# Between two graph layers: first loads issued elsewhere and earlier, first masks unpacked in halves, the last block's rest moved

## The chip, the cores and the metric

One core of one Trainium2 chip. The metric is the device time of one launch in microseconds, the median of several runs. The engines are called TensorE (PE in the profile), VectorE (DVE), ScalarE (ACT), GpSimd (POOL) and SyncE (SP); "ACTq" and "SPq" are the DMA issues from ScalarE's and SyncE's queues.

## The reference

```python
# x: 10000 x 128, adj: 10000 x 10000 (sparse in value, dense in storage), all fp32
h  = item_feat @ W_item.T + b_item
b  = x @ W_user.T + b_user
x1 = layernorm(x + relu(adj @ h + b))
Wh = x1 @ W
e  = leaky_relu(Wh @ a[:128] + (Wh @ a[128:]).T, 0.2)       # 10000 x 10000
att = softmax(where(adj > 0, e, -9e15), axis=1)
out = layernorm(x1 + elu(att @ Wh))
```

## The kernel before

The kernel has two stages. Layer 1 goes over 20 blocks of 512 rows (the last, block 19 or NB, has 272). A block is cut into 10 chunks of 8 steps (the last of 7), 79 steps in all, and a step contracts 128 of the 10000 columns. VectorE turns the raw adjacency into `adj_t`, TensorE contracts it with `h`, ScalarE makes 0/1 masks of it (`mask_out`), and VectorE packs eight steps' masks into bits in three operations (`pack1`, `pack2`, `pack3`); the bits go to `mask_dram`. The rest of a block (ReLU, residual, layernorm statistics, two scores per row, the normed rows `x1`, their sum) runs one block later, between the chunks. A score pair per row, t (of the column side) and s (of the row side), goes to `t_dram` and `s_dram`, and `x1` to `x1_dram`. A running maximum of t is kept.

Layer 2 goes over 10 super blocks of 1024 rows, again with 79 steps. For a step VectorE makes the weights `prob = max(f, c) * mask` (L848): f is the exponential of the capped row scores (`f_row`), c a column per step made from t (`c_col`), and the masks come from an unpack of a chunk's bits into the two buffers of `unpacked` (L781), called within the chunk before. `prob` has 8 slots, so VectorE can be 8 steps ahead. TensorE contracts them with `awh`, the right factors: x1 rows times `ab_col`, made by ScalarE in groups of 4 steps (`right_factors`), which TensorE waits for in the first super block. In the first super block the loads, the t columns (`t_blocks`, turned into `t_cols`, then `columns` and `ab_columns`) and the right factors are made in parts, so that it can start early.

There is no scheduler: every engine's order is the order of its program, with semaphores counted, and a wait holds up all that stands behind it on its engine or queue. Between the layers the order on VectorE is: residual of block 19, rest of the packing, statistics and scores of block 19, the maximum of t over all partitions (TensorE turns the column `t_part`, VectorE takes the top, TensorE broadcasts it), the t columns, three `shift` values, the cap of the first 1024 row scores, `ab_columns(0)`, then the rest of block 19 (`normed`, `pack3`, `summed`), and the first unpack. SyncE's order is: masks of super blocks 0 and 1, right factors' rows for steps 0 to 31, t columns for steps 0 to 63, first row scores, rows for steps 32 to 63, x1 for the residual, and the rest. S1 is 64, Q is 32, SPC is 8, NB is 19, NC is 10.

Of the kernel before, what the change touches and what calls it, by code (L numbers as in the profile page):

```python
# [27 lines left out]
def resnorm_two_graph_layers(nc, x, adj, item, w_item, b_item, w_user, b_user, w_att, a_att, out):  # L28
# [28 lines left out]
    assert NC % 2 == 0 and NB % 2 == 1 and UPB % RAW == 0 and 0 < DUP < P and TG > HG and NK == NC  # L57
    assert TAIL == 2 * P + 16 and S1 % SG == 0 and BASE[3] + S1 * Q <= NB * IB

    def steps_of(c):  # L60
        return SPC if c < NC - 1 else LS

    with ExitStack() as ctx:
# [198 lines left out]
        def is_first(k):  # L262
            return isinstance(k, int) and k == 0
# [38 lines left out]
        def _(sp):  # L302
# [56 lines left out]
            def load_t(part):  # L359
                lo, hi = (0, S1) if part == 0 else (S1, STEPS)  # L360
                for a in range(A):
                    src = t_dram[:, BASE[a] + lo * Q:BASE[a] + hi * Q].rearrange("o (s j) -> (o s) j", j=Q)
                    if part == 0:
                        src = src.rearrange("(b s) j -> s b j", s=Q)
                        dst = t_blocks[a * Q:(a + 1) * Q, 0:S1].rearrange("p (b j) -> p b j", j=Q)
                    else:
                        dst = t_blocks[a * Q:a * Q + hi - lo, S1:S1 + Q]
                    sp.dma_start(dst, src).then_inc(t_loaded[part], 16)

# [10 lines left out]
            load_mask(0, 0)  # L380
            load_mask(1, 1)
            sp.wait_ge(x1_stored_dram, 16 * NB)
            sp.wait_ge(half_turned, last + 2 * 6)
            load_right(0)
            sp.wait_ge(t_stored_dram, 16 * NB)
            sp.wait_ge(s_stored_dram, 16 * NB)
            load_t(0)
            sp.wait_ge(half_turned, last + 2 * 8)
            sp.dma_start(f_row[:, 0:SB], s_dram[:, 0:SB].to_broadcast([P, SB])).then_inc(s_loaded[0], 16)
            load_right(1)  # L390
# [186 lines left out]
        def _(dve):  # L577
# [155 lines left out]

            blocks(dve, transposes)
            residual(NB, TAIL)
            pack2(NB, NC - 2, TW)
            pack3(NB, NC - 2, TW)
            row_stats1(NB, TAIL)
            scores(NB, TAIL)
            dve.wait_ge(t_max_taken, NB + 1)  # L740
            nc.vector.reduce_max(t_part[:, :], t_max[:, :], AX_X).then_inc(top_partial, 1)
            pack1(NB, NC - 1, TW)
            dve.wait_ge(top_turned, 1)
            nc.vector.reduce_max(t_top[:, :], ps_top[0:1, 0:P], AX_X).then_inc(top_found, 1)
            pack2(NB, NC - 1, TW)
            dve.wait_ge(t_loaded[0], 16 * A)
            nc.vector.transpose(t_cols[:, 0:S1], t_blocks[:, 0:S1]).then_inc(t_cols_made, 1)
            dve.wait_ge(top_broadcast, 1)
# [10 lines left out]
            def ab_columns(part):  # L759
                lo, hi = (0, S1) if part == 0 else (S1, STEPS)  # L760
                dve.wait_ge(columns_made, part + 1)
                nc.vector.tensor_tensor(ab_col[:, lo:hi], a_col[:, lo:hi], bit_inv[:, lo:hi], ALU.mult).then_inc(ab_made, 1)
# [4 lines left out]
            ab_columns(0)  # L767
            normed(NB, TAIL)
            pack3(NB, NC - 1, TW)
            summed(NB, TAIL)  # L770

            def unpack(k, par, width, c):
                w = width // 4
                n = steps_of(c)
                if c == 0:
                    dve.wait_ge(mask_loaded[par], (k + 1) * 16 if par == 1 else (k + 2) * 16)
                if is_first(k) and c == 0:
                    dve.wait_ge(chunk_contracted, NC * (NB + 1))
                if not (is_first(k) and c < 2):
                    dve.wait_ge(weights_made, k * STEPS + ((c - 1) * SPC if c > 0 else -LS))  # L780
                nc.vector.tensor_tensor(unpacked[:, c % 2, 0:n, 0:w], packed_in[:, par, c, None, 0:w].to_broadcast([P, n, w]),  # L781
                                        bit_of[:, 0:n, None].to_broadcast([P, n, w]), ALU.bitwise_and).then_inc(mask_unpacked, 1)

# [48 lines left out]
            def layer2(k, par, width, first):  # L832
                if first:
                    unpack(0, 0, SB, 0)
                    dve.wait_ge(mask_made, NC * (NB + 1))
                dve.wait_ge(f_ready, k + 1)
                for c in range(NC):
                    if first and c == 8:
                        dve.wait_ge(columns_made, 2)
                    dve.wait_ge(mask_unpacked, k * NC + c + 1)  # L840
                    for n in range(steps_of(c)):
# [9 lines left out]
                        if n == 2:  # L851
                            if c < NC - 1:
                                unpack(k, par, width, c + 1)
                            elif not (isinstance(k, int) and k == NK - 1):
                                unpack(k + 1, 1 - par, KW if isinstance(k, int) and k == NK - 2 else SB, 0)
                    if first and c == 2:
                        dve.wait_ge(t_loaded[1], 16 * A)
                        nc.vector.transpose(t_cols[:, S1:S1 + Q], t_blocks[:, S1:S1 + Q]).then_inc(t_cols_made, 1)
                    if first and c == 4:
                        ab_columns(1)  # L860
# [62 lines left out]
        def _(act):  # L923
# [68 lines left out]
            def layer1(k, par, width, first, nxt=IB):  # L992
                for c in range(NC):
                    if c % 2 == 1:
                        loads_ahead(k, c, nxt)
                    mask_chunk(k, c, width)
                    if not first:
                        if c == 0:
                            relu(k - 1, 1 - par, IB)
                        if c == 1:  # L1000
                            store_masks(k - 1, 1)
                        if c == 4:
                            deviations(k - 1, IB)
                        if c == 6:
                            x1_stored(k - 1)
                        if c == 8:
                            scores_out(k - 1)
                    if c == HC + 1:
                        store_masks(k, 0)

            layer1(0, 0, IB, True)
# [13 lines left out]
            def columns(part):  # L1025
                lo, hi = (0, S1) if part == 0 else (S1, STEPS)
                act.wait_ge(t_cols_made, part + 1)
# [20 lines left out]
            act.wait_ge(awh_loaded[0], 16 * A)  # L1048
            right_factors(0, SG)
            x1_stored(NB)  # L1050
            scores_out(NB)
            store_masks(NB, 1)
            right_factors(SG, S1 // 2)
            act.wait_ge(awh_loaded[1], 16 * A)
            right_factors(S1 // 2, S1)
            columns(1)
            act.wait_ge(x1_sum_product, 1)
            nc.scalar.activation(x_mean[:, :], ps_top[:, 0:P], ACT.Copy, scale=1.0 / N).then_inc(x1_mean_made, 1)
            act.wait_ge(wh_mean_product, 1)
            nc.scalar.copy(wh_mean[:, :], ps_top[:, 2 * P:2 * P + D]).then_inc(wh_mean_ready, 1)  # L1060
            act.wait_ge(ab_made, 2)
            act.wait_ge(awh_loaded[2], 16 * A)
# [99 lines left out]
```

## Time and profile before

| | us |
|---|---|
| median of 3 runs | 2799.47 (2798.51 to 2801.46) |
| profiled execution | 2799.53 |
| its span in the profile | 2797.5 |
| TensorE busy | 2746.7 (98%) |
| VectorE busy | 2439.3 (87%) |
| ScalarE busy | 889.2 (32%) |

The profile is of one execution on the chip. Times in its views count from the start of the span. An engine is busy while an instruction of it runs; a wait is put down to what released it. A matmul of 512 fp32 columns shows as two instructions. A group's mean can mix shapes. Layer 1 ends and layer 2 begins at about half of the span.

### The profile page before, as it was taken

The numbers are of one execution on the slowest core, as the hardware profiler recorded it, in microseconds if no ns is written. First come the engines' busy times: TensorE is split into PE (matmuls) and PEld (weight loads), VectorE is DVE, ScalarE is ACT, GpSimd is POOL, SyncE is SP. The second block draws the span as 40 slices with busy tenths as digits, with TensorE's granted clock in tenths as the row PEclk, the third lists the DMA queues.
The fourth block names the chain that finished last, engine by engine and source line by source line (L and its number), as shares of the span: only waits on it lengthen the run. The fifth ranks groups of instructions, "written<-read, shape, count | busy, mean of one in ns | idle before, by whom it ended". The sixth has DMA issues, their size and how long they took to land.

```text
span 2797.5 us, 22810 instructions
## 1 busy us (share of the span) xinstructions
PE 2746.7 (98%) x6955; PEld 1280.3 (46%) x6955; DVE 2439.3 (87%) x2654; ACT 889.2 (32%) x710; POOL 3.5 (0%) x33
## 2 busy tenths in 40 slices
PE   7999999999999999999989999999999999999997
PEld 5444444444444444444544444444444444444454
DVE  3888888888888888888889898989898989898987
ACT  2555555555555555555550010101010101010111
POOL 0000000000000000000000000000000000000000
PEclk9999999999999999999999999999999999999999
DMA  9999999999999999999880000000000101010000
GB/s 237 323 312 326 306 313 315 315 315 313 315 314 318 312 317 311 316 312 324 257 227 0 19 16 19 15 19 15 19 25 9 34 0 34 0 34 0 15 8 13
DMA packets 340292, 468.18 MB, mean 167 GB/s; under 512 B 57880, under 2 KB 174856, under 8 KB 340104
## 3 DMA queue, kind: packets, MB, share of 16 engines
q1 hardware_dynamic: 202008, 239.32, 29.7%
q10 hardware_dynamic: 138224, 228.15, 26.9%
q8 instruction: 26, 0.43, 0.1%
q14 instruction: 34, 0.28, 0.0%
HBM read 443.85 MB, written 23.55 MB: 167 GB/s over the span
## 4 chain that ended last, share of the span: by engine, by line
PE 96%; DMA 2%; DVE 1%; ACTq 0%; issue 0%; ACT 0%; SPq 0%; DVEq 0%
PE bank L512 46%; PE bank L552 24%; PE bank L553 23%; DMA area_r<-in_adj_dram 1%; PE bank L510 1%; PE bank L490 1%; PE bank L540 1%; DMA area_p<-in_L_gnn_item_feat_dram 1%; DVE adj_t L596 0%; ACTq L291 0%; PE bank L466 0%; DMA area_r<-s_scratch 0%; PE bank L458 0%; DMA b_user_col<-in_L_gnn_b_user_dram 0%; DMA s_scratch<-ts_row 0%
## 5 line engine op out<-in xcount | busy, mean ns | idle before, releaser
L512 PE MATMUL bank<-adj_t,area_h 128*128 128x512 f32 (+1 forms) x3160 | 1335.4, 583 | 3.5 <-DVE adj_t L596 3.5
L596 DVE STREAM_TRANSPOSE adj_t<-area_r 128x2048 f32<-128x2048 f32 (+3 forms) x400 | 892.5, 2231 | 177.4 <-PE bank L512 89.9
L848 DVE SCALAR_TENSOR_TENSOR adj_t<-area_r,c_col,area_h 128x1024 f32<-128x1024 uint8 (+2 forms) x790 | 954.1, 1256 | 104.5 <-PE bank L553 103.5
L512 PEld LDWEIGHTS bank<-adj_t,area_h 128*128 128x128 f32 x3160 | 597.8, 190 | 718.3 <-issue 707.3
L950 ACT ACTIVATE mask_out<-adj_t 128x4096 uint8<-128x4096 f32 (+1 forms) x200 | 699.9, 3501 | 648.8 <-DVE packing L670 371.5
L552 PE MATMUL bank<-adj_t,area_r 128*128 128x512 f32 x1580 | 807.8, 593 | 9.2 <-DVE adj_t L848 9.2
L553 PE MATMUL bank<-adj_t,area_r 128*128 128x512 f32 (+1 forms) x1580 | 775.9, 573 | 0.0
L553 PEld LDWEIGHTS bank<-adj_t,area_r 128*128 128x128 f32 x1580 | 300.5, 190 | 378.4 <-issue 378.4
L552 PEld LDWEIGHTS bank<-adj_t,area_r 128*128 128x128 f32 x1580 | 299.6, 190 | 351.3 <-issue 333.5
L781 DVE TENSOR_TENSOR area_h<-area_p,bit_of 128x2048 uint32<-128x2048 uint32 (+1 forms) x100 | 220.9, 2209 | 0.0
L1072 ACT COPY area_h<-bank 128x512 f32<-128x512 f32 x10 | 5.9, 586 | 469.1 <-PE bank L553 469.1
L670 DVE SCALAR_TENSOR_TENSOR packing<-mask_out 128x512 uint32<-128x512 uint32 (+1 forms) x200 | 134.0, 670 | 1.9 <-ACT mask_out L950 1.9
L1090 ACT ACTIVATE area_h<-area_h,den 128x128 f32<-128x128 f32 x72 | 22.0, 388 | 168.4 <-DVE area_h L800 168.4
L676 DVE SCALAR_TENSOR_TENSOR packing<-packing 128x256 uint32<-128x256 uint32 (+1 forms) x200 | 75.4, 377 | 0.0
L1098 ACT ACT_TABLE_LOAD x9 | 11.5, 1283 | 149.8 <-DVE mv L821 149.8
L1104 ACT ACTIVATE area_s<-area_h,mean_r,rstd_o 128x128 f32<-128x128 f32 x72 | 28.7, 480 | 95.8 <-DVE mean_r L829 95.8
L685 DVE SCALAR_TENSOR_TENSOR packed<-packing 128x128 uint32<-128x128 uint32 (+1 forms) x200 | 49.4, 247 | 0.0
L1081 ACT COPY den<-bank 128x3 f32<-128x3 f32 (+1 forms) x27 | 2.6, 170 | 112.2 <-PE bank L540 112.2
L696 DVE TENSOR_TENSOR area_h<-bank,b_item_row 128x512 f32<-128x512 f32 (+1 forms) x20 | 12.6, 674 | 25.5 <-PE bank L466 25.5
L1035 ACT ACT_TABLE_LOAD x8 | 10.3, 1283 | 58.1 <-DVE area_r L757 56.1
L650 DVE TENSOR_SCALAR area_s<-bank,mv,rstd_o 128x128 f32<-128x128 f32 (+1 forms) x79 | 27.0, 404 | 1.3 <-issue 0.5
L466 PE MATMUL bank<-w_t,area_p 128*128 128x128 f32 x158 | 23.3, 312 | 3.1 <-ACT area_p L940 3.1
(121 smaller groups left out, 465.0 us busy)
## 6 DMA issues: line engine op xcount, KB each, us to landing
area_r<-in_adj_dram SPq DMA_DIRECT2D x312, 512.0 KB, 10.0
area_r<-in_adj_dram ACTq DMA_DIRECT2D x312, 512.0 KB, 10.6
area_r<-in_adj_dram SPq DMA_DIRECT2D x78, 480.0 KB, 8.8
area_r<-in_adj_dram ACTq DMA_DIRECT2D x78, 480.0 KB, 8.6
mask_scratch<-packed ACTq DMA_DIRECT2D x40, 320.0 KB, 9.4
area_p<-mask_scratch SPq DMA_DIRECT2D x20, 640.0 KB, 6.1
x_scratch<-area_s ACTq DMA_DIRECT2D x20, 256.0 KB, 8.6
area_h<-x_scratch SPq DMA_DIRECT2D x10, 512.0 KB, 4.0
```

What stands on the lines that cost most here:

```text
L490: mm = nc.tensor.matmul(ps_z[t // 2][0:m, (t % 2) * TZ:(t % 2 + 1) * TZ], yz[:, t * P:t * P + m], z_right[:, :], start=True, stop=True)
L512: mm = nc.tensor.matmul(acc1[par][:, 0:live], h[:, c * SPC + s, :], adj_t[:, c % 2, s * width:s * width + live], start=(c == 0 and s == 0) ...
L552: nc.tensor.matmul(acc2[par][0][:, 0:IB], awh[:, b, :], prob[:, slot, 0:IB], start=b == 0, stop=b == STEPS - 1)
L553: nc.tensor.matmul(acc2[par][1][:, 0:width - IB], awh[:, b, :], prob[:, slot, IB:width], start=b == 0, stop=b == STEPS - 1).then_inc(step_ ...
L596: nc.vector.transpose(dst, src).then_inc(half_turned, 1)
L670: nc.vector.scalar_tensor_tensor(out=packs[:, 0:4, 0:w], in0=m[:, 0:4, :], scalar=4, in1=m[:, 4:8, :], op0=ALU.logical_shift_left, op1=ALU ...
L676: nc.vector.scalar_tensor_tensor(out=packs[:, 4:6, 0:w], in0=packs[:, 0:2, 0:w], scalar=2, in1=packs[:, 2:4, 0:w], op0=ALU.logical_shift_l ...
L685: nc.vector.scalar_tensor_tensor(out=packed[:, c // HC, at:at + w], in0=packs[:, 4, 0:w], scalar=1, in1=packs[:, 5, 0:w], op0=ALU.logical_ ...
L781: nc.vector.tensor_tensor(unpacked[:, c % 2, 0:n, 0:w], packed_in[:, par, c, None, 0:w].to_broadcast([P, n, w]), bit_of[:, 0:n, None].to_b ...
L848: nc.vector.scalar_tensor_tensor(out=prob[:, n, 0:width], in0=lhs, scalar=c_col[:, b:b + 1], in1=unpacked[:, c % 2, n, 0:width // 4].bitca ...
L950: nc.scalar.activation(mask_out[:, c % 2, 0:w], adj_t[:, c % 2, 0:w], ACT.Sign).then_inc(mask_made, 1)
L1104: last = nc.scalar.activation(o_out[0:m, t, :], quot[0:m, t * D:(t + 1) * D], ACT.Identity, bias=mean_r[0:m, t:t + 1], scale=rstd_o[0:m, t ...
```

## The change

- The load of the first 1024 row scores (`f_row[:, 0:SB]`) is no longer issued by SyncE behind the t columns, but by ScalarE in its chunk 7 of block 19, with a wait for the scores of blocks 0 to 16 only.
- The first part of the t columns holds 32 steps instead of 64, is loaded from blocks 0 to 16 only, and stands on SyncE's queue ahead of the right factors. The second part holds the other 47, in eight DMAs instead of four, and is turned after chunk 1 instead of 2; its `ab_columns` come after chunk 2 instead of 4.
- The first unpack is made in two halves of 4 steps: one behind block 19's residual, one behind `ab_columns(0)`.
- The last packing, `normed` and `summed` of block 19 move behind chunk 0 of layer 2.
- ScalarE makes the right factors of all 32 first steps before it sends block 19's scores, x1 and masks; then the second `columns`; the other factors follow.

```diff
@@ SyncE @@
             def load_t(part):
-                lo, hi = (0, S1) if part == 0 else (S1, STEPS)
-                for a in range(A):
-                    src = t_dram[:, BASE[a] + lo * Q:BASE[a] + hi * Q].rearrange("o (s j) -> (o s) j", j=Q)
...
+                for lo in ((0,) if part == 0 else (Q, 2 * Q)):
+                    n = min(STEPS, lo + Q) - lo
+                    for a in range(A):
+                        src = t_dram[:, BASE[a] + lo * Q:BASE[a] + (lo + n) * Q].rearrange("o (s j) -> (o s) j", j=Q)
+                        sp.dma_start(t_blocks[a * Q:a * Q + n, lo:lo + Q], src).then_inc(t_loaded[part], 16)
...
             load_mask(1, 1)
+            sp.wait_ge(t_stored_dram, 16 * (NB - 2))
+            load_t(0)
             sp.wait_ge(x1_stored_dram, 16 * NB)
             sp.wait_ge(half_turned, last + 2 * 6)
             load_right(0)
-            sp.wait_ge(t_stored_dram, 16 * NB)
-            sp.wait_ge(s_stored_dram, 16 * NB)
-            load_t(0)
             sp.wait_ge(half_turned, last + 2 * 8)
-            sp.dma_start(f_row[:, 0:SB], s_dram[:, 0:SB].to_broadcast([P, SB])).then_inc(s_loaded[0], 16)
             load_right(1)
@@ VectorE, behind the last block @@
             residual(NB, TAIL)
-            pack2(NB, NC - 2, TW)
-            pack3(NB, NC - 2, TW)
+            unpack(0, 0, SB, 0, (0, SPC // 2))
             row_stats1(NB, TAIL)
             scores(NB, TAIL)
             dve.wait_ge(t_max_taken, NB + 1)
             nc.vector.reduce_max(t_part[:, :], t_max[:, :], AX_X).then_inc(top_partial, 1)
-            pack1(NB, NC - 1, TW)
+            dve.wait_ge(t_loaded[0], 16 * A)
+            nc.vector.transpose(t_cols[:, 0:Q], t_blocks[:, 0:Q]).then_inc(t_cols_made, 1)
             dve.wait_ge(top_turned, 1)
             nc.vector.reduce_max(t_top[:, :], ps_top[0:1, 0:P], AX_X).then_inc(top_found, 1)
-            pack2(NB, NC - 1, TW)
-            dve.wait_ge(t_loaded[0], 16 * A)
-            nc.vector.transpose(t_cols[:, 0:S1], t_blocks[:, 0:S1]).then_inc(t_cols_made, 1)
             dve.wait_ge(top_broadcast, 1)
...
             capped(0)
             dve.wait_ge(constants_made, 9)
             ab_columns(0)
-            normed(NB, TAIL)
-            pack3(NB, NC - 1, TW)
-            summed(NB, TAIL)
+            unpack(0, 0, SB, 0, (SPC // 2, SPC))
@@ VectorE, layer2 @@
                 if first:
-                    unpack(0, 0, SB, 0)
                     dve.wait_ge(mask_made, NC * (NB + 1))
...
+                    if first and c == 0:
+                        normed(NB, TAIL)
+                        pack2(NB, NC - 2, TW)
+                        pack3(NB, NC - 2, TW)
+                        pack1(NB, NC - 1, TW)
+                        pack2(NB, NC - 1, TW)
+                        pack3(NB, NC - 1, TW)
+                        summed(NB, TAIL)
+                    if first and c == 1:
+                        dve.wait_ge(t_loaded[1], 16 * 2 * A)
+                        nc.vector.transpose(t_cols[:, Q:3 * Q], t_blocks[:, Q:3 * Q]).then_inc(t_cols_made, 1)
                     if first and c == 2:
-                        dve.wait_ge(t_loaded[1], 16 * A)
-                        nc.vector.transpose(t_cols[:, S1:S1 + Q], t_blocks[:, S1:S1 + Q]).then_inc(t_cols_made, 1)
-                    if first and c == 4:
                         ab_columns(1)
@@ ScalarE, layer1 @@
+                    if isinstance(k, int) and k == NB and c == 7:
+                        act.wait_ge(half_turned, k * HALVES + 2 * 8)
+                        act.wait_ge(s_stored_dram, 16 * (NB - 2))
+                        act.dma_start(f_row[:, 0:SB], s_dram[:, 0:SB].to_broadcast([P, SB])).then_inc(s_loaded[0], 16)
@@ ScalarE, between the layers @@
             f_part(0)
             act.wait_ge(ab_made, 1)
             act.wait_ge(awh_loaded[0], 16 * A)
-            right_factors(0, SG)
+            right_factors(0, Q)
+            scores_out(NB)
             x1_stored(NB)
-            scores_out(NB)
             store_masks(NB, 1)
-            right_factors(SG, S1 // 2)
+            columns(1)
+            act.wait_ge(ab_made, 2)
             act.wait_ge(awh_loaded[1], 16 * A)
-            right_factors(S1 // 2, S1)
-            columns(1)
+            right_factors(Q, S1)
...
-            act.wait_ge(ab_made, 2)
             act.wait_ge(awh_loaded[2], 16 * A)
             right_factors(S1, STEPS)
```

`unpack` gains an argument for the steps, and counts `mask_unpacked` up only with the last of a chunk; `columns` and `ab_columns` use Q in place of S1 as the border of their two parts.

## Rows read from the trace of the kernel before

**Rows 1.** The page: the span, and TensorE's busy time, share and instructions.
```profile
span 2797.5 us, 22810 instructions
...
PE 2746.7 (98%) x6955; PEld 1280.3 (46%) x6955; DVE 2439.3 (87%) x2654; ACT 889.2 (32%) x710; POOL 3.5 (0%) x33
```

**Rows 2.** Timeline, TensorE alone: start us, length us, instructions, [idle before <-releaser].
```profile
1426.96 0.58 PE L532 MATMUL bank<-t_top,ones 1*128 1x1 f32 x2 [0.37 <-DVE t_top L744]
1427.47 0.38 PE L498 MATMUL bank<-z_right,ts_col 128*8 128x128 f32 x1
1437.10 2.04 PE L552 MATMUL bank<-adj_t,area_r 128*128 128x512 f32 x2 [9.25 <-DVE adj_t L848]
```

**Rows 3.** The chain that ended last, around the border: start us, length us, what.
```profile
1416.72 4.82 DMA s_scratch<-ts_row
...
1424.09 6.62 DMA area_r<-s_scratch
```

**Rows 4.** Timeline, VectorE alone, same stretch.
```profile
1422.71 0.30 DVE L676 SCALAR_TENSOR_TENSOR packing<-packing 128x144 uint32<-128x144 uint32 x1
...
1423.93 0.68 DVE L616 BATCH_NORM_STATS2 stats<-bank 128x6 f32<-128x128 f32 x3 [0.65 <-PE bank L490]
...
1426.18 0.45 DVE L670 SCALAR_TENSOR_TENSOR packing<-mask_out 128x288 uint32<-128x288 uint32 x1
...
1429.46 0.14 DVE L752 TENSOR_SCALAR shift<-bank 128x1 f32<-128x1 f32 x1
1430.81 0.75 DVE L757 TENSOR_SCALAR area_r<-area_r,shift 128x1024 f32<-128x1024 f32 x1 [1.21 <-DMA area_r<-s_scratch]
...
1431.62 1.03 DVE L650 TENSOR_SCALAR area_s<-bank,mv,rstd_o 128x128 f32<-128x128 f32 x3
...
1433.25 2.27 DVE L781 TENSOR_TENSOR area_h<-area_p,bit_of 128x2048 uint32<-128x2048 uint32 x1
1435.67 3.67 DVE L848 SCALAR_TENSOR_TENSOR adj_t<-area_r,c_col,area_h 128x1024 f32<-128x1024 f32 x3
...
1441.46 9.65 DVE L848 SCALAR_TENSOR_TENSOR adj_t<-area_r,c_col,area_h 128x1024 f32<-128x1024 f32 x8
```

**Rows 5.** Timeline, ScalarE and its DMA issues (ACTq).
```profile
1431.60 1.15 ACT L1035 ACTIVATE area_r<-area_r,shift 128x1024 f32<-128x1024 f32 x1 [1.38 <-DVE area_r L757]
...
1434.18 0.26 ACTq L989 DMA_DIRECT2D t_scratch<-ts_row  x1
...
1437.12 1.27 ACT L1041 ACTIVATE area_r<-area_r,ab_col 128x127 f32<-128x127 f32 x4
```

**Rows 6.** Timeline, SyncE's DMA issues; length is the queue's issuing time.
```profile
1402.27 6.34 SPq L351 DMA_DIRECT2D area_p<-mask_scratch  x4
1412.72 6.90 SPq L374 DMA_DIRECT2D area_r<-x_scratch  x4
1421.60 2.44 SPq L368 DMA_DIRECT2D t_blocks<-t_scratch  x4
...
1439.28 1.68 SPq L368 DMA_DIRECT2D t_blocks<-t_scratch  x4
```

**Rows 7.** Groups by line and form, VectorE, layer 2: count | busy us, mean ns | idle before.
```profile
L781 DVE TENSOR_TENSOR area_h<-area_p,bit_of 128x2048 uint32<-128x2048 uint32 x80 | 182.8, 2285 | 0.0
...
L781 DVE TENSOR_TENSOR area_h<-area_p,bit_of 128x1372 uint32<-128x1372 uint32 x1 | 1.6, 1582 | 0.0
```

**Rows 8.** Stretches: us, busy us (instructions) by engine, granted clock (1.00 is full), DMA share, GB/s.
```profile
1426.00:1427.00 1.00, 0.31 (x2) 0.12 (x2) 0.96 (x6) 0.85 (x2) 0.00 (x0) 0.87 0.99 203
...
1437.10:1440.52 3.42, 3.42 (x4) 1.48 (x5) 3.42 (x3) 3.42 (x15) 0.00 (x0) 0.52 1.15 281
1440.52:1443.96 3.44, 3.44 (x10) 1.52 (x9) 3.44 (x4) 3.44 (x15) 0.00 (x0) 1.00 0.62 178
```

**Rows 9.** DMA issues between 1380 and 1460 us: KB each, median us to landing.
```profile
area_r<-s_scratch SPq DMA_DIRECT2D x1, 512.0 KB, 6.6
...
t_blocks<-t_scratch SPq DMA_DIRECT2D x4, 8.0 KB, 3.8
```

More of the change, by code:

```diff
@@ L57, in resnorm_two_graph_layers @@
     assert NC % 2 == 0 and NB % 2 == 1 and UPB % RAW == 0 and 0 < DUP < P and TG > HG and NK == NC
-    assert TAIL == 2 * P + 16 and S1 % SG == 0 and BASE[3] + S1 * Q <= NB * IB
+    assert TAIL == 2 * P + 16 and S1 % SG == 0 and BASE[3] + S1 * Q <= NB * IB and BASE[3] + Q * Q <= (NB - 2) * IB
     def steps_of(c):
@@ L359, in load_t @@
             def load_t(part):
-                lo, hi = (0, S1) if part == 0 else (S1, STEPS)
-                for a in range(A):
-                    src = t_dram[:, BASE[a] + lo * Q:BASE[a] + hi * Q].rearrange("o (s j) -> (o s) j", j=Q)
[L363 to L368, printed above, removed]
+                for lo in ((0,) if part == 0 else (Q, 2 * Q)):
[3 more added lines that the diff above has]
+                        sp.dma_start(t_blocks[a * Q:a * Q + n, lo:lo + Q], src).then_inc(t_loaded[part], 16)
             def load_right(part):
@@ L734, in _, with unpack @@
             blocks(dve, transposes)
+            def unpack(k, par, width, c, steps=None):
+                w = width // 4
+                lo, hi = steps or (0, steps_of(c))
+                n = hi - lo
+                if c == 0:
+                    dve.wait_ge(mask_loaded[par], (k + 1) * 16 if par == 1 else (k + 2) * 16)
+                if is_first(k) and c == 0:
+                    dve.wait_ge(chunk_contracted, NC * (NB + 1))
+                if not (is_first(k) and c < 2):
+                    dve.wait_ge(weights_made, k * STEPS + ((c - 1) * SPC if c > 0 else -LS))
+                done = nc.vector.tensor_tensor(unpacked[:, c % 2, lo:hi, 0:w], packed_in[:, par, c, None, 0:w].to_broadcast([P, n, w]),
+                                               bit_of[:, lo:hi, None].to_broadcast([P, n, w]), ALU.bitwise_and)
+                if hi == steps_of(c):
+                    done.then_inc(mask_unpacked, 1)
             residual(NB, TAIL)
-            pack2(NB, NC - 2, TW)
-            pack3(NB, NC - 2, TW)
+            unpack(0, 0, SB, 0, (0, SPC // 2))
             row_stats1(NB, TAIL)
@@ L759, in ab_columns @@
             def ab_columns(part):
-                lo, hi = (0, S1) if part == 0 else (S1, STEPS)
+                lo, hi = (0, Q) if part == 0 else (Q, STEPS)
                 dve.wait_ge(columns_made, part + 1)
@@ L767, in _ @@
             ab_columns(0)
-            normed(NB, TAIL)
-            pack3(NB, NC - 1, TW)
-            summed(NB, TAIL)
[L772 to L782, printed above, removed]
+            unpack(0, 0, SB, 0, (SPC // 2, SPC))
             def quotient(k, width):
@@ L837, in layer2 @@
                 for c in range(NC):
-                    if first and c == 8:
+                    if first and c == Q // SPC:
                         dve.wait_ge(columns_made, 2)
@@ L1025, in columns @@
             def columns(part):
-                lo, hi = (0, S1) if part == 0 else (S1, STEPS)
+                lo, hi = (0, Q) if part == 0 else (Q, STEPS)
                 act.wait_ge(t_cols_made, part + 1)
```

## The prediction, made before the changed kernel was run

> **What bounds the kernel now.** I read the page first: TensorE is busy for 2746.7 of 2797.5 us [rows 1]. With 98% there, only its idle time and its slow time can be won, and the page puts both at the two ends and around 1430 us. TensorE's own timeline shows the place: its last small matmul ends at about 1427.8, and then it is idle for 9.25 us until VectorE's first weights of the second layer are there, at 1437.10 [rows 2]. After that a step (four matmul instructions) takes 1.72 us, two of them in 3.44 us, at the full clock [rows 8]. VectorE needs 1.20 us for a step's weights (8 in 9.65 us) and 2.2 us for an unpack once in eight steps [rows 4, 7], 1.47 us a step in all, so in the whole second layer TensorE is the bound. Whatever makes its first matmul earlier makes the end earlier by the same, unless a new wait eats it. The change touches only this stretch.
>
> The chain of waits says why 1437.10: the store of the row scores of block 18 takes 4.82 us from 1416.72, SyncE waits for it before it issues the t loads and, behind them, the load of the first row scores, and this load (1424.09) lands 6.62 us later, at 1430.71 [rows 3]. On VectorE's timeline the cap of the row scores starts at 1430.81, though the shifts it needs were ready at 1429.60; behind it stand 1.63 us of the last block's rest and a whole unpack of 2.27 us, before the first weights at 1435.67 [rows 4]. TensorE starts 1.43 us after these (1437.10 less 1435.67).
>
> **The change, step by step.**
>
> 1. First half of the unpack, between the residual and the statistics. The page has no unpack of 4 steps (1024 words). 2048 words take 2285 ns and 1372 take 1582 ns [rows 7]: 1.04 ns a word, so 1024 take about 1.22 us. VectorE is free for it at 1422.71, where pack2 starts now, and the statistics start at 1423.93, as TensorE's z rows are ready [rows 4]. 1.22 us in a hole of 1.22 us: cost 0 to 0.1 us. Its masks are issued from 1402.27 to 1408.61 [rows 6]; with a landing as long as the row scores' 6.6 us [rows 9] the last is there at about 1415. The chain up to t_part is unchanged otherwise.
>
> 2. The transpose of 32 t columns takes the place of pack1 (0.45 us at 1426.18) ahead of the search for the top, which waits for TensorE anyway. The t loads now need only blocks 0 to 16 and stand behind the masks on SyncE's queue: from 1408.61, four issues; they took 2.44 us before, so until about 1411, and the next wait on that queue, for block 18's x1, lasts until 1412.72 as it does now [rows 6]. So nothing behind them is later, and the second part of the right factors is issued some 5 us earlier than now. The t blocks have 16 us to land. Cost 0. This takes away the wait that held the shifts back: TensorE's broadcast of the top ends at 1427.54 [rows 2], the last shift now ends at 1429.60. Three shifts in a row take about 0.25 us (0.14 us each, overlapping), so they are made at about 1427.83: 1.77 us earlier.
>
> 3. The first row scores are issued on ScalarE's queue when chunk 7 is turned, about 1411, instead of at 1424.09. They have 17 us where 6.6 us are enough today, among the same right-factor traffic [rows 9]. The issue itself takes some 0.4 us of ScalarE's queue between two mask chunks, where ScalarE is idle. So the cap starts behind the shifts, at 1427.9 instead of 1430.81, and ends at 1428.65.
>
> 4. From there: VectorE's ab columns and the second half of the unpack. Now the step from the cap's start to that of the last block's rest is 1431.62 - 1430.81 = 0.81 us [rows 4]. So the half starts at 1428.7 and ends at 1429.9. ScalarE in parallel: its exponential starts as the cap ends and takes 1.15 us [rows 5], until 1429.8, just inside. From the end of the unpack to the first weights there are now 0.15 us (1433.25 + 2.27 to 1435.67). First weights at 1430.05, first matmul 1.43 us later, at 1431.5. ScalarE's first group of right factors (1.27 us and a copy) [rows 5] is ready at about 1431.1, just before. **TensorE starts 1437.1 - 1431.5 = 5.6 us earlier.**
>
> In terms: 1.63 us of the last block's rest leave the chain, half of the unpack leaves it (2.27 - 1.22 = 1.05), and the cap starts 2.9 us earlier: 5.6 us.
>
> 5. What is late next. The rest of the last block is paid after chunk 0 (8 steps). Its cost: 1.63 us, plus pack2 0.30, pack3 no more than that, pack1 0.45 and pack2 0.30 [rows 4]: 3.0 us. Before, VectorE was far ahead. Now, counting from the first weights (S): the weights of step 11, behind a second unpack, are made at S + 11 x 1.20 + 2 x 2.20 + 3.0 + 1.28 + 0.15 = S + 22.0. TensorE wants step 11 at S + 1.43 + 11 x 1.717 + X = S + 20.3 + X, where X is what it lost at the start. So X can't be less than about 1.7 us. By coincidence that is what the clock costs now: the first step takes 3.42 us instead of 1.72 us, at granted 0.52 (the level of 1.2 GHz) [rows 8]. With the same clock loss, the rest of the block costs 0; if the clock came back sooner, VectorE would hold TensorE instead. Bounds of this term: 0 and, with 1 us of more bubbles, 1 us. From step 12 on VectorE gains 2 us on each chunk.
>
> 6. ScalarE's order. After eight groups of right factors (about 1.27 us each [rows 5], until 1440) it sends the last scores, the last x1 (ready about 1443), masks, and then waits for the remaining t columns. The scores' store to the t loads' issue takes 5.1 us now (1434.18 to 1439.28) [rows 5, 6], so 1445.3; eight issues of 0.42 us (1.68 us for 4) [rows 6] and 3.8 us to land [rows 9]: 1452.5. VectorE asks for them at the end of chunk 1, S + 26.6 = 1456.6. Columns and ab columns are done after chunk 2, by about 1472; TensorE needs group 8 (step 32) at 1433 + 32 x 1.72 = 1488. 14 us of margin: cost 0. Without that cover each us later than 1488 would cost a us.
>
> **The clock.** The profile shows the clock fall to half between 1426 and 1427 (0.87 in that us), and TensorE's first step of layer 2 at half rate [rows 8]. In the changed kernel it has still fallen by the restart. That is 3.42 us of work at 1.2 GHz, 1.7 us lost. No row shows a restart after a shorter pause of this kind, so I keep both ends open: the loss may be smaller, 1.0 say (then the 1.7 of point 5 binds), or, if as much again is waited for, up to 3.4. The likely value stays 1.7, with some weight above it.
> The Trainium skill, "TensorE: Matmul & The Clock Gate", section "What's actually happening", says that the activity count runs freely and does not start anew with the kernel, so that the moment of the rise varies from run to run. By that the loss of 1.7 us in this one execution is a sample and no constant, and the sum could come out about a us smaller; one profile can't show it.
>
> **Sum.** 5.6 us earlier start; less 0.1 for point 1, less some 0.3 for clock and bubbles, mean of what is open: 5.2 us. The profiled execution took 2799.53 us (span 2797.5 and 2.0 around it), the median of the runs is 2799.47, so the same base serves: 2799.5 - 5.2 = 2794.3 us, 0.19% less. What a measurement here can tell from no change is 0.2%, 5.6 us: the forecast lies right at it, a little inside.
>
> **Rivals.**
> - Full gain, with nothing lost: the start is 5.6 to 6 us earlier (a shift or a semaphore step quicker than my rows) and the clock loss is as before. 2793.2 to 2793.9. Speaks for it: nearly every term is a difference of rows. Chance 0.36. My forecast's own case (4.2 to 5.6 us gained): 0.42.
> - Clock or rest bites: TensorE restarts and runs at 1.2 GHz for longer than 3.4 us, or VectorE's deferred rest holds steps 8 and 11 for more than reckoned. 1.1 to 1.7 us given back: about 2795.5. The rows have one such restart, with 1.7 us lost. Chance 0.12. (The free count of the page named above is the rule behind it.)
> - The load does not get early: ScalarE's queue shares the engines with 2 MB of right factors from 1412.72, and the row scores land no sooner than now. Then the cap stays at 1430.8 and only the rest and half the unpack leave the chain: 2.7 us, 2796.8. Against: 17 us of time for 512 KB. Chance 0.06.
> - Slower: the remaining t columns come so late that VectorE stands at the end of chunk 1, with TensorE behind. Their loads now hang on ScalarE's eight groups and a store. VectorE must make step 16 by about 1460.5; 1452.5 is the reckoned landing, so it decides from 9 us later on, and past 11 us more, a landing after 1471, the kernel would be over 0.2% slower, at 2805 or more. Chance 0.04.
>
> **How the numbers follow.** Faster by over 0.2%: the first rival and a little of noise, 0.38. Within: 0.57. Slower by over 0.2%: 0.05 with what I have not thought of. The range: from 2792.3 (full gain, quicker chain and the spread of the medians) to 2797.5 (the load not early), which leaves out the slower case and the tails.
>
> **What would show it.** In the changed profile: the first second-layer matmul at 1431.5 (the base case); the shifts at 1427.8; the cap right behind them and not released by a DMA; two unpacks of about 1.22 us; the half-clock stretch after the restart of 3.4 us; no wait of TensorE on VectorE's weights over 0.5 us around steps 8 and 11 (about 1446 and 1452); the t columns' transpose at about 1457 without a DMA wait. Wrong it would be if TensorE waited in the first super block for weights or right factors, or if layer 1's last block itself ran differently with the loads that now fall into it.

## The result, and the profile after

The changed kernel takes 2795.16 us (median of 17 runs, 2793.57 to 2797.78), the one before 2799.51 us (17 runs, 2798.28 to 2803.58): ratio 0.9983, 95% interval 0.9975 to 0.9990. The medians differ by 4.35 us, 0.16%, which is inside the 0.2% that tells a change from none here. I had forecast 2794.3 us and "within 0.2%" as the likeliest. The profiled execution took 2795.10 us.

The page: span and engines. It is 4.5 us shorter than in [rows 1], with the same busy time.
```profile
span 2793.0 us, 22816 instructions
...
PE 2746.6 (98%) x6955; PEld 1280.5 (46%) x6955; DVE 2439.0 (87%) x2655; ACT 889.0 (32%) x710; POOL 3.5 (0%) x33
```

TensorE's timeline between the layers (compare [rows 2]). The idle time before its first second-layer matmul is 3.62 us in place of 9.25.
```profile
1427.62 0.58 PE L527 MATMUL bank<-t_top,ones 1*128 1x1 f32 x2 [0.37 <-DVE t_top L754]
1428.14 0.38 PE L493 MATMUL bank<-z_right,ts_col 128*8 128x128 f32 x1
1432.13 2.04 PE L547 MATMUL bank<-adj_t,area_r 128*128 128x512 f32 x2 [3.62 <-DVE adj_t L840]
```

VectorE's timeline (compare [rows 4]). Every number must be read from the start of the last block's residual, because layer 1 itself ended 0.56 us later in this execution: 1422.91, against 1422.35 before.
```profile
1422.91 0.44 DVE L595 TENSOR_TENSOR area_s<-area_s 128x272 f32<-128x272 f32 x1 [4.46 <-ACT area_s L969]
1423.27 1.22 DVE L740 TENSOR_TENSOR area_h<-area_p,bit_of 128x1024 uint32<-128x1024 uint32 x1
1424.49 0.68 DVE L611 BATCH_NORM_STATS2 stats<-bank 128x6 f32<-128x128 f32 x3
...
1428.24 0.16 DVE L757 TENSOR_SCALAR shift<-bank 128x1 f32<-128x1 f32 x1 [0.67 <-PE bank L527]
...
1428.57 0.75 DVE L764 TENSOR_SCALAR area_r<-area_r,shift 128x1024 f32<-128x1024 f32 x1
1429.24 0.18 DVE L769 TENSOR_TENSOR ab_col<-a_col,bit_inv 128x32 f32<-128x32 f32 x1
1429.34 1.22 DVE L740 TENSOR_TENSOR area_h<-area_p,bit_of 128x1024 uint32<-128x1024 uint32 x1
1430.70 3.67 DVE L840 SCALAR_TENSOR_TENSOR adj_t<-area_r,c_col,area_h 128x1024 f32<-128x1024 f32 x3
...
1442.48 1.03 DVE L645 TENSOR_SCALAR area_s<-bank,mv,rstd_o 128x128 f32<-128x128 f32 x3
...
1445.42 3.66 DVE L840 SCALAR_TENSOR_TENSOR adj_t<-area_r,c_col,area_h 128x1024 f32<-128x1024 f32 x3
1449.01 2.27 DVE L740 TENSOR_TENSOR area_h<-area_p,bit_of 128x2048 uint32<-128x2048 uint32 x1
1451.21 6.05 DVE L840 SCALAR_TENSOR_TENSOR adj_t<-area_r,c_col,area_h 128x1024 f32<-128x1024 f32 x5
1457.19 0.23 DVE L859 STREAM_TRANSPOSE t_cols<-t_blocks 128x64 f32<-128x64 f32 x1
```
To be seen: the first half of the unpack fills the hole before the statistics, which start 1.58 us after the residual as before; the shifts now wait for TensorE's broadcast and no longer for a load; the cap follows them with no wait on a DMA; the moved rest of the block lies between 1442.48 and 1445.42; and the late t columns' transpose at 1457.19 waits for nothing.

The DMA issues of ScalarE and SyncE (compare [rows 5, 6]).
```profile
1411.47 0.37 ACTq L1014 DMA_DIRECT2D area_r<-s_scratch  x1
...
1440.76 0.26 ACTq L990 DMA_DIRECT2D t_scratch<-ts_row  x1
```
```profile
1402.83 5.89 SPq L351 DMA_DIRECT2D area_p<-mask_scratch  x4
1408.77 3.58 SPq L364 DMA_DIRECT2D t_blocks<-t_scratch  x4
1412.95 19.05 SPq L370 DMA_DIRECT2D area_r<-x_scratch  x8
...
1441.95 3.52 SPq L364 DMA_DIRECT2D t_blocks<-t_scratch  x8
```

Stretches around the restart, the granted clock third from the end (compare [rows 8]). TensorE works at 1.2 GHz until some 4 us after its restart, longer than the 3.4 us before.
```profile
1432.13:1435.68 3.55, 3.55 (x5) 1.47 (x6) 3.55 (x3) 3.55 (x15) 0.00 (x0) 0.50 1.21 210
1435.68:1437.70 2.02, 2.02 (x5) 0.90 (x4) 2.02 (x3) 2.02 (x9) 0.00 (x0) 0.85 1.20 199
1437.70:1441.13 3.43, 3.43 (x9) 1.52 (x8) 3.43 (x4) 3.03 (x13) 0.00 (x0) 1.00 0.67 121
```

**Two measures.** From here on I use two lengths of each profile. The *border* runs from the start of the last block's residual on VectorE to the first second-layer matmul. The *start-up loss* is the start of step 12 less that of step 0, less 12 x 1.717 us, the pace at the full clock. Before: border 14.75 us, loss 1.71. After: 9.22 and 2.14. So the span's 4.5 us are 5.53 of the border, less 0.43 of loss, less the 0.56 us that layer 1 ended later. What follows step 12 is constant: the span less the first matmul's start less the loss is 1358.7 us in twelve of the thirteen profiles of this study (the other is e7).

### The profile page after: what moved, and what is told of

Its sections match the earlier page's. It is cut to its first block, busy times and chain, and to the rows that moved or that the text cites. A ratio compares the mean times of both kernels' runs of the same rounds, so it can differ in the third digit from the quotient of the medians.

```text
span 2793.0 us, 22816 instructions
## 1 busy us (share of the span) xinstructions
PE 2746.6 (98%) x6955; PEld 1280.5 (46%) x6955; DVE 2439.0 (87%) x2655; ACT 889.0 (32%) x710; POOL 3.5 (0%) x33
## 4 chain that ended last, share of the span: by engine, by line
PE 95%; DMA 2%; DVE 1%; SPq 0%; ACT 0%; issue 0%; ACTq 0%; DVEq 0%
PE bank L507 45%; PE bank L547 24%; PE bank L548 23%; DMA area_r<-in_adj_dram 1%; DMA area_p<-in_L_gnn_item_feat_dram 1%; PE bank L505 1%; PE bank L485 1%; PE bank L535 1%; DVE adj_t L591 1%; PE bank L461 0%; PE bank L453 0%; DMA b_user_col<-in_L_gnn_b_user_dram 0%; SPq L291 0%; ACTq L291 0%; DVE area_h L740 0%
## 5 line engine op out<-in xcount | busy, mean ns | idle before, releaser
L740 DVE TENSOR_TENSOR area_h<-area_p,bit_of 128x2048 uint32<-128x2048 uint32 (+4 forms) x101 | 220.9, 2187 | 0.0
L1040 ACT ACT_TABLE_LOAD x8 | 10.3, 1283 | 58.1 <-DVE area_r L764 56.1
L1046 ACT ACTIVATE area_r<-area_r,ab_col 128x127 f32<-128x127 f32 x79 | 24.9, 390 | 11.3 <-DVE ab_col L769 11.3
```

The costliest lines, as they stand in the source:

```text
L740: done = nc.vector.tensor_tensor(unpacked[:, c % 2, lo:hi, 0:w], packed_in[:, par, c, None, 0:w].to_broadcast([P, n, w]), bit_of[:, lo:hi, ...
```

## The experiments

Every row is read from one profiled execution; e9 and e10 were also timed several times beside the kernel before. The results come first. "Gain" is by how much border plus loss is less than the 16.46 us before.

| | border us | loss us | gain us | span us |
|---|---|---|---|---|
| before | 14.75 | 1.71 | | 2797.5 |
| changed | 9.22 | 2.14 | 5.1 | 2793.0 |
| e1 early loads alone | 11.91 | 2.18 | 2.4 | 2795.4 |
| e2 unpack whole | 10.16 | 2.44 | 3.9 | 2793.9 |
| e3 rest on the chain | 12.15 | 2.78 | 1.5 | 2794.9 |
| e4 row scores on SyncE | 11.61 | 1.65 | 3.2 | 2796.5 |
| e5 clock kept | 9.06 | 1.48 | 5.9 | 2791.8 |
| e6 clock kept, rest later | 9.11 | 0.44 | 6.9 | 2794.5 |
| e7 t columns late | 9.21 | 2.46 | | 2800.5 |
| e8 rest later | 8.90 | 1.74 | 5.8 | 2792.2 |
| e9 e6, unpack later | 9.32 | 0.10 | 7.0 | 2790.1 |
| e10 changed again | 9.11 | 2.71 | 4.6 | 2794.7 |
| e11 before, clock kept | 14.65 | 0.65 | 1.2 | 2796.1 |

**e1, the early loads alone.** The unpack and the last block's rest as before (all diffs are against the changed kernel, but for e11):
```diff
-            unpack(0, 0, SB, 0, (0, SPC // 2))
+            pack2(NB, NC - 2, TW); pack3(NB, NC - 2, TW)
...
             nc.vector.reduce_max(t_part[:, :], t_max[:, :], AX_X).then_inc(top_partial, 1)
+            pack1(NB, NC - 1, TW)
...
             nc.vector.reduce_max(t_top[:, :], ps_top[0:1, 0:P], AX_X).then_inc(top_found, 1)
+            pack2(NB, NC - 1, TW)
...
-            unpack(0, 0, SB, 0, (SPC // 2, SPC))
+            normed(NB, TAIL); pack3(NB, NC - 1, TW); summed(NB, TAIL)
+            unpack(0, 0, SB, 0)
```


> The changed kernel with its early loads, but with the first unpack whole and the last block's packing, normed rows and sum where they were before. I measure the border: from the start of the last block's residual on VectorE to the first matmul of layer 2. Before: 1437.10 - 1422.35 = 14.75 us; changed: 1432.13 - 1422.91 = 9.22 us. My theory (the loads give 2.9 us, the halved unpack 1.05, the moved rest 1.6): the cap starts 5.7 us after the residual, as in the changed kernel, and from there it is 4.86 + 1.43 us as before: border 11.9 to 12.0 us. Rival (the loads are worth nothing by themselves, since VectorE has the work to do anyway): 13.5 us or more.


The first matmul starts 11.91 us after the residual at 1422.60:
```profile
1434.51 2.05 PE L547 MATMUL bank<-adj_t,area_r 128*128 128x512 f32 x2 [6.31 <-DVE adj_t L846]
```
The loads are worth 2.84 us by themselves, as reckoned. The rival falls.

**e2, the unpack whole.**
```diff
-            unpack(0, 0, SB, 0, (0, SPC // 2))
...
-            unpack(0, 0, SB, 0, (SPC // 2, SPC))
+            unpack(0, 0, SB, 0)
```


> The changed kernel with the first unpack whole, behind the ab columns; nothing else differs. Theory: half of the unpack was hidden in a hole and comes back onto the chain, 2.27 - 1.22 = 1.05 us: border 10.3 us instead of 9.22. Rival (the first half delays the statistics and gives nothing): border 9.2 us.


Border 10.16 us, 0.94 more than changed. The half is worth about 1 us. The cap started 0.14 us sooner here (5.52 us after the residual, 5.66 in the changed kernel); with that taken out it is 1.08, where 1.05 was reckoned.

**e3, the rest of the block on the chain.**
```diff
             ab_columns(0)
+            normed(NB, TAIL)
+            pack2(NB, NC - 2, TW); pack3(NB, NC - 2, TW)
+            pack1(NB, NC - 1, TW); pack2(NB, NC - 1, TW); pack3(NB, NC - 1, TW)
+            summed(NB, TAIL)
             unpack(0, 0, SB, 0, (SPC // 2, SPC))
```


> The changed kernel with all that was moved behind chunk 0 (normed rows, packing of chunks 8 and 9, sum) put between the ab columns and the second half of the unpack. Theory: it costs its own length, 3.0 us: border 12.2 us. The loss at half clock after the restart is then the only one (first matmul to the start of step 2: 5.1 to 5.6 us; 3.43 at full clock), and VectorE is nowhere late. Rival (ScalarE's exponential and right factors would have held the start anyway): border under 11.5 us.


Border 12.15 us (the residual starts at 1421.29), 2.93 more than changed: the rest costs its own length.
```profile
1433.44 2.05 PE L547 MATMUL bank<-adj_t,area_r 128*128 128x512 f32 x2 [6.55 <-DVE adj_t L847]
```
The loss was 2.78 us, the largest of all, with no wait on VectorE behind the first matmul, so but for 0.1 us of the first step it is the clock's. From the first matmul to the start of step 2 it took 6.22 us, more than the 5.1 to 5.6 that I had forecast.

**e4, the first row scores on SyncE's queue.**
```diff
             sp.wait_ge(half_turned, last + 2 * 8)
+            sp.wait_ge(s_stored_dram, 16 * (NB - 2))
+            sp.dma_start(f_row[:, 0:SB], s_dram[:, 0:SB].to_broadcast([P, SB])).then_inc(s_loaded[0], 16)
             load_right(1)
```


> The changed kernel with the load of the first row scores back on SyncE's queue, between the two loads of right factors, but waiting only for the scores of blocks 0 to 16. Theory (what made it late was the wait for block 18's scores, not the queue): issued at about 1420, 6.6 to 8.3 us to land, 1426.6 to 1428.3, so the cap still starts behind the shifts and the border is 9.2 to 9.5 us. Rival (ScalarE's queue was needed): the cap is released by this DMA at 1430 or later, border 10.7 us or more.


The rival was right. Border 11.61 us; the cap waits for the load. SyncE's timeline, the load's landing and the cap:
```profile
1414.73 7.33 SPq L370 DMA_DIRECT2D area_r<-x_scratch  x4
1422.16 2.35 SPq L386 DMA_DIRECT2D area_r<-s_scratch  x1
```
```profile
area_r<-s_scratch SPq DMA_DIRECT2D x1, 512.0 KB, 10.3
```
```profile
1432.56 0.75 DVE L766 TENSOR_SCALAR area_r<-area_r,shift 128x1024 f32<-128x1024 f32 x1 [2.53 <-DMA area_r<-s_scratch]
```
The four loads before it hold the queue for 7.33 us, its own issue takes 2.35 us (0.37 on ScalarE's queue), and it lands 10.3 us after the start of its issue, behind 2 MB on the same queue. In the changed kernel, on ScalarE's queue and issued before those 2 MB, it lands after 8.3:
```profile
area_r<-s_scratch ACTq DMA_DIRECT2D x1, 512.0 KB, 8.3
```
So of the loads' 2.84 us this place on SyncE's queue gives back 2.39. It shows that the load must not stand behind the first right factors' rows. It doesn't show that it needs another queue: a load issued by SyncE ahead of those rows was not tried. The Trainium skill, "DMA: Bandwidth & Descriptors", section "Queues, rings and completion order", says that each issuing engine has its own ring on every DMA engine, consumed in order, and that a DMA engine goes round between the queues it has work for. These runs don't contradict it and don't show it: on ScalarE's queue the load was issued at 1411.47, 1.5 us before the first right factors' rows at 1412.95, so it was no late comer.

**e5, the clock kept up.** Matmuls of a constant into a bank that nobody reads:
```diff
+            def keep_busy(n):
+                for _ in range(n):
+                    nc.tensor.matmul(banks[6][:, 0:P], ones[:, :], ones[:, :], start=True, stop=True)
+            keep_busy(3)
             z_rows(NB, TAIL)
+            keep_busy(8)
             pe.wait_ge(top_partial, 1)
...
+            keep_busy(1)
             pe.wait_ge(top_found, 1)
...
             scores_back(NB)
+            keep_busy(15)
```


> The changed kernel with 27 matmuls of a constant (128 columns, into a bank that nobody reads) laid into TensorE's waits between the layers: 3 before the z rows, 8 behind them, 1 before the top, 15 before layer 2. They compute nothing that is used. I measure the start-up loss: the start of step 12 less that of step 0, less 12 x 1.717 us. Changed kernel: about 2.1 us, all of it from the clock. Theory: the clock stays at its full level, the border is 9.0 to 9.2 us, and the loss goes down to 1.6 us only, since VectorE's moved rest then holds step 11 (its weights are made 20.5 us after the first matmul); TensorE shows waits on VectorE's weights of 1.6 us in all around steps 8 and 11. Rival (the rest of the block isn't a floor): loss under 0.5 us and no such wait. Rival (clock falls all the same): loss of 2 us or more.


The clock stayed at its full level, here in the stretch up to the restart:
```profile
1428.00:1432.00 4.00, 3.48 (x29) 3.22 (x29) 3.86 (x5) 3.39 (x10) 0.00 (x0) 1.00 1.21 210
```
The loss went to 1.48 us (forecast 1.6). What is left are waits on VectorE's weights, 0.4 us at step 3 (behind the second unpack, which I had not reckoned) and 1.0 us at steps 8 and 11, where I had forecast 1.6. The first step is 0.1 us long of itself. Steps 8 and 11 on TensorE:
```profile
1446.19 1.10 PE L555 MATMUL bank<-adj_t,area_r 128*128 128x512 f32 x2 [0.16 <-DVE adj_t L848]
...
1451.89 1.13 PE L555 MATMUL bank<-adj_t,area_r 128*128 128x512 f32 x2 [0.31 <-DVE adj_t L848]
```
The waits shown (0.47 us) are shorter than the loss, because the ends of matmuls are modelled and overlap the wait; the starts tell it: 1445.01 to 1446.19 is 1.18 us where 0.86 is the pace, 1450.56 to 1451.89 is 1.33.

A new limit shows at the restart. TensorE waits for ScalarE's first group of right factors there, no longer for VectorE, and ScalarE waits for the load of their rows:
```profile
1430.22 1.27 ACT L1054 ACTIVATE area_r<-area_r,ab_col 128x127 f32<-128x127 f32 x4 [0.36 <-DMA area_r<-x_scratch]
```
So the cap, which the faster turn and broadcast brought from 5.66 to 5.35 us after the residual, made the border only 0.16 us shorter. In e6 and e9 this wait is 0.42 and 0.61 us.

**e6, the rest later too.** The same, and the last block's rest behind chunk 1:
```diff
-                    if first and c == 0:
-                        normed(NB, TAIL)
...
                     if first and c == 1:
                         dve.wait_ge(t_loaded[1], 16 * 2 * A)
                         nc.vector.transpose(t_cols[:, Q:3 * Q], t_blocks[:, Q:3 * Q]).then_inc(t_cols_made, 1)
+                        normed(NB, TAIL)
...
```


> The same with the last block's rest moved once more, from behind chunk 0 to behind chunk 1 (after the transpose of the t columns). Theory: the weights of step 11 are 3.0 us earlier, those of steps 16 and 19 just in time; loss 0 to 0.4 us, border 9.0 to 9.2: about 2 us less than the changed kernel in this stretch, and no late load further on. Rival (something else paces the first steps, ScalarE's right factors or x1 loads): loss stays over 1.2 us or a new wait shows up later in the super block.


Loss 0.44 us, 0.1 of it in the first step and the rest at step 3. The waits at 8 and 11 are gone, and no new one came. The span is long all the same (2794.5), since layer 1 ended 3.4 us later in this execution; the gain in the table leaves that out.

**e7, the t columns late.** The slower rival, forced:
```diff
-            load_t(1)
             sp.wait_ge(x1_stored_dram, 16 * (NB + 1))
...
             sp.dma_start(f_row[:, SB:NP], s_dram[:, SB:NP].to_broadcast([P, NP - SB])).then_inc(s_loaded[1], 16)
+            load_t(1)
```


> The changed kernel with the load of the remaining t columns behind the 4.6 MB load of the other row scores on SyncE's queue: the slower rival of the prediction, forced. Theory: issued at about 1448.5 to 1452 behind 16 us of data, landed at 1465 to 1467; VectorE stands at the end of chunk 1 (1457) for 8 to 10 us, TensorE wants step 16 at 1461.8 and gets it at 1466.5 to 1468.5: 5 to 7 us of wait on VectorE's weights, and the kernel is 5 to 7 us slower than the changed one, about as slow as before. Rival (the margin of the prediction was wrong, more slack on TensorE's side): wait under 2 us.


VectorE stood 7.71 us (forecast 8 to 10) and TensorE 4.31 us (forecast 5 to 7). VectorE's and TensorE's timelines:
```profile
1465.89 0.24 DVE L859 STREAM_TRANSPOSE t_cols<-t_blocks 128x64 f32<-128x64 f32 x1 [7.71 <-DMA t_blocks<-t_scratch]
```
```profile
1467.45 1.10 PE L547 MATMUL bank<-adj_t,area_r 128*128 128x512 f32 x2 [4.31 <-DVE adj_t L840]
1468.38 1.72 PE L548 MATMUL bank<-adj_t,area_r 128*128 128x512 f32 x2
1469.90 1.92 PE L547 MATMUL bank<-adj_t,area_r 128*128 128x512 f32 x2
```
The constant of 1358.7 us became 1365.0: 6.3 us, 4.3 of wait and 2.0 mostly of a second spell at half clock, in which a line of two instructions shows 1.92 us instead of 1.02. The kernel took 2802.58 us, 7.5 more than the changed one's profiled execution (forecast 5 to 7); 0.9 of that is layer 1 ending later. The mechanism is as the prediction had it, and in this execution the late load cost a clock loss besides its wait.

**e8, the rest later, clock not kept.** The move of e6 without the added matmuls.


> The changed kernel with only the move of the last block's rest to behind chunk 1, no added matmuls. Theory: nothing is won, as the clock's loss after the restart (1.6 to 2.8 us in the runs so far) is larger than what VectorE's rest asks for (1.6): loss equal to half the time TensorE works at the low level, 1.6 to 2.8 us, border 9.2. Rival (VectorE's rest cost something in the changed kernel): loss under 1.5 us.


Loss 1.74 us, within the spread of the clock. Border 8.90 us, 0.32 less than changed, since the clock happened to fall later (between 1428 and 1429; in the changed kernel it stood at 0.53 from 1426.0 to 1426.9 already), so that the top's turn and broadcast ran faster and the cap came 5.34 us after the residual instead of 5.66. Nothing shows a cost of VectorE's rest while the clock's loss is larger.

**e9, the version that beats both.** e6 and one line:
```diff
-                        if n == 2:
+                        if n == (5 if first and c == 0 else 2):
                             if c < NC - 1:
                                 unpack(k, par, width, c + 1)
```


> The last run's kernel with clock kept and rest later, and in chunk 0 of the first super block the next unpack behind weights 5 instead of 2. Theory: the 0.4 us at step 3 (weights 3 stood behind the unpack) go too: loss 0.1 us (start of step 12 less step 0, less 12 x 1.717), border 9.1 us, so from the last block's residual to step 12 it is 5.6 + 1.6 us less than before and 2 to 2.5 us less than in the changed kernel; over five rounds about 7.5 us faster than before, ratio 0.9973 (interval some 0.0005 either way). Rival: the time moves as layer 1's start moves, and no more than the changed kernel's 4 to 5.5 us is to be seen.


Loss 0.10 us. The time is 2792.18 us (median of 5 runs, 2791.46 to 2793.94), ratio 0.9963 (0.9951 to 0.9976) to before. TensorE's restart is released by ScalarE's first group of right factors, as in e5 and e6, which makes the border 9.32 us instead of the forecast 9.1. The stretches up to the restart and behind it run at full clock:
```profile
1431.25 1.12 PE L555 MATMUL bank<-adj_t,area_r 128*128 128x512 f32 x2 [0.78 <-ACT area_r L1053]
```
```profile
1424.00:1428.00 4.00, 3.40 (x29) 3.01 (x29) 2.68 (x18) 2.32 (x5) 0.00 (x0) 1.00 1.22 205
1428.00:1432.00 4.00, 3.23 (x25) 2.77 (x24) 3.86 (x6) 3.32 (x10) 0.00 (x0) 1.00 1.21 207
1431.25:1434.78 3.53, 3.53 (x8) 1.62 (x9) 3.53 (x4) 3.53 (x14) 0.00 (x0) 1.00 1.20 210
```
The two measures explain 7.0 us of gain, a ratio of 0.9975, and the interval holds that. The medians differ by more, 9.3 us. Against e10's profile the span is 4.6 us shorter, of which 2.4 us are in the two measures and 2.2 us are layer 1 ending earlier; as said below, that part arises where the programs don't differ.

**e10, the changed kernel again.**


> The changed kernel once more, in the same five rounds. Theory: border 9.2 us, 5.5 us less than before; clock loss somewhere between 1.6 and 2.8 us by the moment of the restart; over the rounds 5 us faster than before, ratio 0.998. Rival: the gain of the border is partly given back in each run, and the ratio is 0.999 or more.


2796.84 us (12 runs) against 2801.52 us for before on that chip (17 runs), ratio 0.9981 (0.9972 to 0.9989). Border 9.11, loss 2.71: the same kernel lost 0.6 us more to the clock than in its first profile, the low level lasting all through the first 5.27 us after the restart:
```profile
1433.23:1438.50 5.27, 5.27 (x7) 2.17 (x8) 5.27 (x4) 5.27 (x22) 0.00 (x0) 0.50 1.21 203
```

**e11, the kernel before with its clock kept.** The same `keep_busy` calls in the kernel before, with 37 in the last place.


> The kernel before with the same kind of added matmuls (3, 8, 1 and 37 of them) in TensorE's waits; nothing else changed. Theory: the border stays at 14.6 to 14.75 us, as the loads set it; the loss after the first matmul (1.7 us in the profile before) goes to 0.1 to 0.4 us, since VectorE has nothing to catch up there. Rival (TensorE's start-up loss has another cause than the clock): loss 1.6 us or more.


Border 14.65 us, loss 0.65 us instead of 1.71. The rival falls: the start-up loss was the clock's. It is more than I had said because step 3 waits behind the second unpack here too (0.31 us shown, 0.47 by the starts):
```profile
1442.39 1.13 PE L560 MATMUL bank<-adj_t,area_r 128*128 128x512 f32 x2 [0.31 <-DVE adj_t L856]
```

## Why the prediction was right, point by point

The forecast of 2794.3 us was 0.9 us under the median, and the range and the likeliest class held. By its steps:

1. First half of the unpack: 1.22 us forecast and measured; the statistics start 1.58 us after the residual in both. Cost 0. e2 shows its worth.
2. T columns early: the issue took 3.58 us instead of the reckoned 2.44 but ended at 1412.35, still inside the wait for block 18's x1, so it delayed nothing. The last shift ends 5.62 us after the residual (7.25 before): 1.63 us earlier, forecast 1.77. Most of the 0.14 us between them is TensorE's turn of the partial maxima, which took 0.37 us at the low clock where it had taken 0.27 at the full one. The broadcast took 0.58 us in both.
3. Row scores early: issued at 1411.47, landed after 8.3 us (6.6 before) at 1419.8, well before the shifts, which now release the cap. So the rival of a load that isn't early falls. But e4 shows that the reason I gave for its lateness, the wait for block 18's scores, was only half of it: the place behind the right factors on SyncE's queue makes it late as well, without that wait.
4. The start: 9.22 us after the residual, forecast 9.15 (1431.5 less 1422.35). The 5.6 us came as 5.53, and e1 and e2 give it in parts: loads 2.84 (e1), half unpack 0.94 (e2), and 1.75 remains for the moved rest, against 1.63 reckoned. With all its packing the rest is 2.93 us long (e3), of which 1.3 us lay in VectorE's waits before.
5. What is late next: the rest took 2.94 us, forecast 3.0. The floor of about 1.7 us on TensorE's loss is real, and measured at 1.48 us (e5), but it never showed in the changed kernel, since the clock costs as much or more. What I missed in this step is the smaller wait at step 3.
6. ScalarE's order: the scores' store to the t loads took 1.2 us (1440.76 to 1441.95), not the 5.1 reckoned from before. In both kernels SyncE had to wait for that store to land; before, the DMA engines were full in that stretch (share 1.19 from 1434 to 1436), and in the changed kernel nearly idle (0.09 from 1440 to 1442). The columns were there by 1457 without a wait, and the right factors' ninth group began at 1469.3, some 20 us before TensorE's need (step 32, at about 1489). Cost 0, with more margin than claimed; e7 shows what happens once it is used up.

**The clock** is the term that was mis-sized, as a value and as a spread. I took 1.7 us with "some weight above it" and 0.3 us in the sum for clock and bubbles together. The changed kernel lost 0.43 us more than the one before in its first profile, and 1.0 us more in e10. Where the clock fell, the profiles show a loss of 1.65, 1.71, 1.74, 2.14, 2.18, 2.44, 2.46, 2.71 and 2.78 us: a mean of 2.2 us, and the 1.71 of the profile before was near the low end. None shows less than 1.65, and the 1.0 that I kept as an end did not come up; the 3.4 at the other end did not either. That the moment of the rise varies from run to run, as the Trainium skill's "TensorE: Matmul & The Clock Gate" says under "What's actually happening", is seen directly in the changed kernel's two profiles, 2.14 and 2.71 us.

From 5.53 us at the border and 5.1 with the loss, to 4.35 in the medians: the difference is inside the interval (2.8 to 7.0 us by it), and e10's medians give 4.7 us. That the median lies only 0.9 us from the forecast is partly luck: the clock's loss alone spreads over more than a us from one execution to the next.

The prediction named one more way to be wrong, a last block that runs differently with the loads that now fall into it. It doesn't: from the issue of the first scores' store, at about 187 us, to the last block's residual it is 1235.03 to 1235.05 us in all thirteen profiles. So the change costs nothing in layer 1 from there on. The residual's start scatters from 1421.3 to 1426.3 us, and all of that arises in the first 187 us, where the programs don't differ and where the profiles show stalls and spells at half clock.

## What to carry to other kernels

Where one engine is busy 98% of the time, look for the border at which it stands, take the chain across it apart, and ask of each instruction whether it feeds the first one behind the border; what doesn't can be paid later, up to the point where the other engine's lead is used up, which can be worked out from the two paces. A load that is on such a chain wants a queue with nothing large ahead of it, besides an early wait. And the idle time at a border has a second price, the clock. Filling TensorE's waits with matmuls of a constant took border and loss together down by 0.8 to 1.3 us (e5, against the two profiles of the changed kernel). It was 1.9 to 2.4 us once the next limit, VectorE's moved work and one unpack, was taken away as well (e9).

## What the runs showed of the hardware that was not expected

A 4.31 us wait of TensorE inside layer 2 (e7) was followed by a spell at half clock that began only after the restart: the first line of two instructions behind the wait still took 1.10 us, near its usual 1.02, the next ones 1.72 and 1.92. It cost up to 2 us more.

How long an issue holds the issuing engine differs for one and the same 512 KB load: 0.37 us on ScalarE's queue, 2.35 us in e4, straight behind four loads of right factors' rows, and 0.43 us in the kernel before, on SyncE's queue too but with four small loads of t columns between it and those rows:
```profile
1424.09 0.43 SPq L389 DMA_DIRECT2D area_r<-s_scratch  x1
```
What holds the engine, no run here takes apart.
